# A Mamba-2 layer with a feed-forward layer: clamps, transposes, norms and the last scaling put elsewhere in the order of work

**Profile.** How to read it: one execution, slowest core, us unless ns; L and a number is a source line. 1 busy time by engine, 2 the same in 40 slices (tenths; PEclk the granted TensorE clock), 3 DMA queues, 4 the chain that set the end, 5 groups by cost and what they waited for, 6 DMA issues and landing times.

```text
span 1890.8 us, 27981 instructions
## 1 busy us (share of the span) xinstructions
PE 1809.1 (96%) x9906; PEld 1467.1 (78%) x9906; DVE 1373.0 (73%) x2141; ACT 1301.4 (69%) x2528; POOL 787.7 (42%) x611
## 2 busy tenths in 40 slices
PE   6878999999999999999999999999999998899997
PEld 5657888888878888787878787888888877677786
DVE  4677877787778778887787788868787878535423
ACT  4877778786868676867787687867777775333342
POOL 2322525343434343434444343444343424355453
PEclk9999999999999999999999999999999999999999
DMA  3335433343334343534352325243533353133342
GB/s 123 139 105 189 126 117 100 123 134 112 95 124 148 106 121 101 170 101 126 101 170 89 122 80 171 81 134 93 172 99 133 93 167 100 41 92 104 110 130 67
DMA packets 134105, 222.68 MB, mean 118 GB/s; under 512 B 11600, under 2 KB 65616, under 8 KB 125520
## 3 DMA queue, kind: packets, MB, share of 16 engines
q1 hardware_dynamic: 133968, 220.91, 37.2%
HBM read 215.62 MB, written 5.24 MB: 117 GB/s over the span
## 4 chain that ended last, share of the span: by engine, by line
PE 78%; ACT 11%; DVE 4%; issue 3%; POOL 2%; DMA 1%; SPq 0%; DVEq 0%; ACTq 0%; POOLq 0%
PE bank L1318 21%; PE bank L1320 20%; PE bank L1319 20%; ACT pm L679 5%; PE bank L1375 5%; PE bank L1385 4%; PE bank L1357 3%; PE bank L1367 3%; ACT sg L709 1%; ACT sw_h L610 1%; POOL yT_l L513 1%; ACT L665 1%; ACT x_ch L660 1%; DMA raw<-w_stream 1%; PE bank L1343 1%
## 5 line engine op out<-in xcount | busy, mean ns | idle before, releaser
L476 POOL TENSOR_TENSOR sw_l<-raw,sw_h 128x512 fp32r<-128x512 f32 x334 | 433.7, 1304 | 802.0 <-ACT sw_h L610 801.8
L1318 PE MATMUL bank<-xT_h,sw_h 128*128 128x512 f32 x1336 | 546.7, 409 | 9.5 <-DVE x_ch L992 3.9
L1320 PE MATMUL bank<-xT_l,sw_h 128*128 128x512 f32 x1336 | 524.2, 392 | 0.0
L1319 PE MATMUL bank<-xT_h,sw_l 128*128 128x512 f32 x1336 | 523.9, 392 | 0.0
L904 DVE SCALAR_TENSOR_TENSOR x_ch<-bank,cpar,x_ch 128x511 f32<-128x511 f32 (+2 forms) x384 | 286.8, 748 | 115.0 <-ACT x_ch L660 105.9
L679 ACT ACTIVATE pm<-pm,gs 128x128 f32<-128x128 f32 x1024 | 320.2, 394 | 0.0
L1318 PEld LDWEIGHTS bank<-xT_h,sw_h 128*128 128x128 f32 x1336 | 253.3, 190 | 72.8 <-issue 16.5
L1319 PEld LDWEIGHTS bank<-xT_h,sw_l 128*128 128x128 f32 x1336 | 253.4, 190 | 56.1 <-issue 6.9
L1320 PEld LDWEIGHTS bank<-xT_l,sw_h 128*128 128x128 f32 x1336 | 253.0, 189 | 55.3
L1318 PE MATMUL bank<-wo_h,yT_h 128*128 128x512 f32 x600 | 241.7, 403 | 16.5 <-POOL yT_l L513 12.7
L660 ACT ACTIVATE x_ch<-bank,cpar 128x512 f32<-128x512 f32 x128 | 99.3, 776 | 198.5 <-PE bank L1320 198.4
(11 more groups left out here) (114 smaller groups left out, 2530.0 us busy)
## 6 DMA issues: line engine op xcount, KB each, us to landing
raw<-w_stream SPq DMA_DIRECT2D x352, 256.0 KB, 4.8
pm<-css SPq DMA_DIRECT2D x64, 1024.0 KB, 4.8
ebc<-ecs SPq DMA_DIRECT2D x96, 256.0 KB, 4.9
raw<-f_stream SPq DMA_DIRECT2D x91, 256.0 KB, 2.8
acc<-x_in SPq DMA_DIRECT2D x8, 256.0 KB, 5.0
gsd<-acc SPq DMA_DIRECT2D x2, 1024.0 KB, 4.9
gs<-gsd SPq DMA_DIRECT2D x16, 128.0 KB, 4.5
x_ch<-x_in SPq DMA_DIRECT2D x8, 256.0 KB, 5.6
```

The source lines that it names most:

```text
L476: pool.tensor_tensor(sw_l[:, d, :], src, sw_h[:, d, :].bitcast(fp32), ALU.subtract).then_inc(s_lo, 1)
L1318: pe.matmul(to, lh, rh, start=first, stop=False)
L1319: pe.matmul(to, ll, rh, start=False, stop=False)
L1320: return pe.matmul(to, lh, rl, start=False, stop=last)
```

**Starting point.**

| what | value |
|---|---|
| median of 3 runs | 1897.21 us (1895.02 to 1898.83) |
| profiled execution, its own time | 1892.6 us |
| profiled execution, span | 1890.8 us |
| TensorE matmul busy | 1809.1 us (96%) |
| VectorE busy | 1373.0 us (73%) |
| ScalarE busy | 1301.4 us (69%) |
| GpSimd busy | 787.7 us (42%) |

**Task.**

```python
x = hidden_states                       # [2, 512, 512]
x = x + layernorm(mamba2(layernorm(x)))
x = x + layernorm(ffn(layernorm(x)))

def mamba2(x):                          # 128 heads of 64, 8 groups, state 128, chunks of 128 tokens
    gate, xBC, dt = split(x @ in_proj_w.T)
    X, B, C = split(silu(causal_conv4(xBC) + conv_b))
    dt = clip(softplus(dt + dt_bias), 1e-3, 100);  cs = cumsum(dt * A) within a chunk
    L = where(l >= s, exp(cs[l] - cs[s]), 0)
    y = ((C B^T) * L) @ (X dt) + exp(cs) * (C @ state) + D * X      # chunk by chunk
    y = rmsnorm_by_group(y * silu(gate)) * norm_w
    return y @ out_proj_w.T

def ffn(x):                             # every linear layer has a low-rank part of rank 16
    return lin2(silu(lin1(x)) * lin3(x))  # 512 -> 1376 -> 512
```

**Modification.** In the first period the clamps of the first chunk's decays go from ScalarE to VectorE. The transposes of x for chunks 1 to 3 of the first unit, and of chunk 1 of the last, with the products and scores that follow on VectorE, go behind the first slice of their step; they stood at the end of the step before, or ahead of the first slice. The first step-size products wait for the tokens' low halves one by one. In the last steps the first part of y is cast two slices after its gate, and the residual and norms of the first sequence come one or more slices later; those of the second come one or two tiles later. The last norm goes by halves, with the scaling on ScalarE. `LAST` is the step 17, `NU` is 16.

```diff
-        T_MID1 = 7
+        T_MID1 = 8
+        def behind(t, c):
+            return t == 1 and c > 0 or t == NU and c == 1
-        def ahead(c):
-            return c in (1, 2)
+        def ahead(t, c):
+            return c in (1, 2) and not behind(t, c)
...
 # GpSimd
-                if what == ("fin", 1):
-                    pool.wait_ge(s_nrm, NC)
-                elif n > 1:
+                if n > 1:
...
+            def last_scale(half):
+                n = NORMS["fin", 1] + half
+                at = slice(2 * half, 2 * half + 2)
+                pool.wait_ge(s_mv, NC * NORMS["fin", 1] - 2 + 2 * half)
+                if half == 0:
+                    pool.wait_ge(s_nrm, NC)
+                pool.tensor_scalar(lnr[:, 0, at], mv[:, at, 1], EPS, None, ALU.add).then_inc(s_lne, 1)
+                pool.wait_ge(s_lne, n)
+                pool.tensor_tensor(lnr[:, 1, at], lnr[:, 0, at], half_neg[:, 0:2], ALU.pow).then_inc(s_lnr, 1)
...
                         advance(ahead_of(s))
+                        if (t, c, n) == (LAST, 1, 1):
+                            y_low(w, 0, 0)
...
-                        y_low(w, a, 0)
+                        if (t, c) != (LAST, 2):
+                            y_low(w, a, 0)
                         y_low(w, a, 1)
...
                 for o in range(OT):
+                    advance(("aux", b, o))
                     if b and o == 1:
                         norm_scale(("fin", 0))
-                    advance(("aux", b, o))
...
-                    if b == 0 and o == 2:
+                    if b == 0 and o == 3:
                         norm_scale(("attn", 1))
-                    if b == 0 and o == 4:
+                    if b == 0 and o == 6:
                         norm_scale(("mid", 1))
                 advance(("w2", b, OT - 1))
-            norm_scale(("fin", 1))
-            for j in range(2):
-                pool.wait_ge(s_nrm, NC + j + 1)
-                pool.tensor_tensor(acc[:, 1, j, :], x_ch[:, 2, j, :], acc[:, 1, j, :], ALU.add).then_inc(s_finp, 1)
+            for half in range(2):
+                last_scale(half)
...
 # ScalarE
-                    act.activation(part, part, ACT.Exp, scale=-1.0).then_inc(s_exp, 1)
+                    act.activation(part, part, ACT.Exp, scale=1.0 if (u, c) == (0, 0) else -1.0).then_inc(s_exp, 1)
...
-                if a is not None:
-                    y_high(w, a, 0)
+                if a is not None and (t, c) != (LAST, 3):
+                    if (t, c) != (LAST, 2):
+                        y_high(w, a, 0)
                     y_high(w, a, 1)
...
                     advance(ahead_of(s))
+                    if (t, c, n) == (LAST, 1, 1):
+                        y_high(w, 0, 0)
...
             tap_first(4)
-            clamped(0, 0, 0)
             tap_first(5)
-            clamped(0, 0, 1)
+            conv_silu(0, 3)
             tap_first(6)
-            clamped(0, 0, 2)
-            clamped(0, 0, 3)
+            conv_silu(0, 4)
             decays(0, 0)
-            conv_silu(0, 3)
-            conv_silu(0, 4)
             tap_first(7)
...
             step(LAST, 2)
+            y_high(NU - 1, O_AT[3][0], 0)
+            y_high(NU - 1, O_AT[3][0], 1)
             for kt in range(KT):
                 token_high(("mid", 0), kt, xp_bank(("T", 0, kt)))
...
+            for j in range(NC):
+                act.wait_ge(s_less, 2 + j // 2)
+                act.activation(x_ch[:, 2, j, :], bank[3 + j][:], ACT.Identity, bias=less[:, j:j + 1], scale=lnr[:, 1, j:j + 1]).then_inc(s_scaled, 1)
...
 # VectorE, step(t, c)
-                    if not ahead(c):
+                    if not ahead(t, c) and not behind(t, c):
                         with_dt(v, c)
                         scores(v, c)
...
                         seen += 1
+                        if seen == 1 and behind(t, c):
+                            with_dt(v, c)
+                            scores(v, c)
...
-                        if seen == min(5, len(ring)) and v is not None:
+                        if seen == min(5, len(ring)) and v is not None and ahead(t, c + 1):
                             with_dt(v, c + 1)
                             scores(v, c + 1)
...
                     if len(ring) > 0:
                         taps(u, ring[0][2])
+                    if behind(t, c):
+                        with_dt(v, c)
+                        scores(v, c)
...
+            def first_clamps(half):
+                if half == 0:
+                    dve.wait_ge(s_cs[0], 16)
+                    dve.wait_ge(s_gs[0], 16)
+                for h in range(half * HH, (half + 1) * HH):
+                    last = dve.tensor_scalar(pm[:, 0, h, :], pm[:, 0, h, :], gs[:, 0, R_CS, h:h + 1], 0.0, ALU.subtract, ALU.min)
+                    if h % 4 == 3:
+                        last.then_inc(s_rel, 1)
...
             for k in range(2, CT):
                 taps(0, k)
+                if k == 5:
+                    first_clamps(0)
+                if k == 6:
+                    first_clamps(1)
...
+            def attn_scale(b):
+                normalise(("attn", b), lambda j: acc[:, b, j, :], lambda j: acc[:, b, j, :])
             def residual(b):
-                normalise(("attn", b), lambda j: acc[:, b, j, :], lambda j: acc[:, b, j, :])
...
                 if n == 3:
-                    residual(0)
+                    attn_scale(0)
             def tail1(n):
                 if n == 0:
+                    residual(0)
+                if n == 1:
                     mid_norm(0)
-                if n == 2:
+                if n == 3:
                     mid_out(0)
...
-            def final(b):
+            def final_scale(b):
                 stats(("fin", b), final_source(b))
...
+            def final_add(b, j):
+                dve.wait_ge(*((s_nrm, j + 1) if b == 0 else (s_scaled, j + 1)))
+                dve.tensor_tensor(acc[:, b, j, :], x_ch[:, 1 + b, j, :], acc[:, b, j, :], ALU.add).then_inc(s_fin, 1)
+            def last_part(half):
+                source = final_source(1)
+                n = NC * (NORMS["fin", 1] - 1)
+                for j in (2 * half, 2 * half + 1):
+                    dve.bn_stats(stat[:, j, :], source(j)).then_inc(s_bn, 1)
+                if half == 0:
+                    dve.wait_ge(s_lnr, NORMS["fin", 0])
+                for j in (2 * half, 2 * half + 1):
+                    dve.wait_ge(s_bn, n + j + 1)
+                    dve.bn_aggr(mv[:, j, :], stat[:, j, :]).then_inc(s_mv, 1)
+            def last_less(half):
+                at = slice(2 * half, 2 * half + 2)
+                dve.wait_ge(s_lnr, NORMS["fin", 1] + half)
+                dve.scalar_tensor_tensor(less[:, at], mv[:, at, 0], -1.0, lnr[:, 1, at], op0=ALU.mult, op1=ALU.mult).then_inc(s_less, 1)
...
                     hidden(b, o)
+                    if b == 1 and o == 0:
+                        for j in range(NC):
+                            final_add(0, j)
...
-                    if b == 0 and o == 3:
+                    if b == 0 and o == 4:
+                        attn_scale(1)
                         residual(1)
                         mid_norm(1)
-                    if b == 0 and o == 5:
+                    if b == 0 and o == 7:
                         mid_out(1)
...
-                final(b)
+                    final_scale(b)
+            last_part(0)
+            last_part(1)
+            last_less(0)
+            final_add(1, 0)
+            last_less(1)
+            for j in range(1, NC):
+                final_add(1, j)
...
 # TensorE
+                        if b == 0 and j == 0:
+                            pe.wait_ge(s_trl, kt + 1)
...
-                    if not ahead(c):
+                    if not ahead(t, c) and not behind(t, c):
                         turn_x(v, c, 0)
                         turn_x(v, c, 1)
...
                         seen += 1
+                        if seen == 1 and behind(t, c):
+                            turn_x(v, c, 0)
+                            turn_x(v, c, 1)
...
                         project(u, s[2])
+                        if n == 0 and behind(t, c):
+                            turn_x(v, c, 0)
+                            turn_x(v, c, 1)
...
-            pe.wait_ge(s_trl, KT)
             step_products(0)
```

More of the change, by code:

```diff
@@ L217, in build @@
         f_silu, f_g, f_hi, f_lo, f_down = sem("f_silu"), sem("f_g"), sem("f_hi"), sem("f_lo"), sem("f_down")
-        f_low2, f_w2, s_finp = sem("f_low2"), sem("f_w2"), sem("s_finp")
+        f_low2, f_w2, s_scaled = sem("f_low2"), sem("f_w2"), sem("s_scaled")
         n_tile = table((b, o) for b in range(BATCH) for o in range(OT))
@@ L260, in m_order @@
                         order += [("gram", v), ("btr", v)] if c == 0 else []
-                        order += [("xt", v, c, 0), ("xt", v, c, 1)] if not ahead(c) else []
+                        order += [("xt", v, c, 0), ("xt", v, c, 1)] if not ahead(t, c) else []
```

(12 more changed lines are left out.)

**Estimate beforehand.** TensorE, busy 96% of the span, was taken to bound the kernel, so waits removed at its two ends save time. Terms 4 + 2 + 1 + 7 + 3 + 4 + 2 = 23 us, less 6, gave 17 us: 1880 us, range 1869 to 1890.

**Outcome.** The kernel needs nearly the same time, 0.26% less.

The changed kernel takes 1889.57 us (median of 12 runs, 1887.40 to 1894.25) against 1894.68 us for the kernel before (12 runs); the ratio is 0.9974 with a 95% interval from 0.9964 to 0.9983, so it is faster by 5 us. The profiled execution took 1891.5 us with a span of 1889.7 us; it lies in the slower half of its kernel's runs and that of before among the fastest, so the two traces differ by 1.1 us where the medians differ by 5.1.

A forecast was written before the change was run, and what follows sets the result against it.

The forecast's parts named there:

- 7 us of waits: Last steps: casting y earlier and splitting norms should give 7 of TensorE's 9.9 us waiting for y and a gate.
- half clock: Both ends: some ten matmuls after gaps run at 0.43 us instead of 0.24; closing gaps gives 4 us in all.
- 4 for the clamps: First period: clamps on VectorE and two SiLUs ahead of the exponentials give back 4 us of TensorE's 4.4 us wait.
- 1 for the step-size products: First period: starting the step-size products by parts is worth about 1 us.
- 2 us for the transposes: First period: transposing behind the first slice saves 2 of TensorE's 3.8 us wait for the state copy.
- The feed-forward part: Placing norms later on GpSimd gives 3 us from the waits for w2's low halves and the up-weights.
- The end: Last norm: four scalings take 2.96 us on VectorE; in halves, with ScalarE scaling while VectorE adds, 2 us go.
- The 6 us taken off beforehand: Whole kernel: 6 us deducted for waits that come back one step later, because VectorE's work is only shifted.

**Why the prediction was wrong.**

The forecast was 1880 us, 17 us faster, with a range from 1869 to 1890. The kernel was faster by 5.1 us (1894.68 to 1889.57, ratio 0.9974), and by 10 us when timed again on another occasion (0.9944). The direction was right; the size was not.

**The main cause: the last unit's transposes, behind the first slice, cost 7 us, and the prediction had no term for them.** It priced this new place only in the first period. Put alone into the kernel before, the place in the last unit made it slower by 7 us (ratio 1.0037, 1.0024 to 1.0050); with that place alone taken back in the changed kernel, the stretch with the last unit's scan fell from 265.02 to 257.59 us. By the means of all traces that stretch is 5.4 us longer with the new place: 3.0 us of waits and 2.4 of slower matmuls. Before, VectorE made the scores right behind the copy of the state, while TensorE ran two gates. In the new place a gate's product and a low half of the output weights are ahead of them on VectorE: the product waits 3.93 us for a SiLU that stands behind ScalarE's exponentials and two table loads of 1.28 us, and the low half 1.38 us for weights. The scores end 11.5 us after the copy began instead of 4.7, and TensorE, done with its gates, waits 4.6 us for them. The 1.7 us wait for the copy that the change took away was the smaller one. One result does not fit a loss of this size: with this place and the order of the last steps both taken back, the time stayed where it was (1887.78 against 1887.33 us for the changed kernel beside it). Taken back alone it gave a ratio of 0.9933, which is 2 or 8 us below the changed kernel, as that is taken at 0.9944 or 0.9974. So what the place costs beside the other changes is open within these bounds.

**The last steps: 7 us of waits and 2 us of half clock were counted, 1.3 us came** (the new order alone: ratio 0.9993, 0.9983 to 1.0003; by the mean of the traces 3 us). The step that failed was to add up TensorE's waits for the gate (3.9 us) and for the low half of y (6.0 us) and to count 7 of these 9.9 as gone. Over all traces TensorE's idle time in these steps fell by 1.0 us (9.6 to 8.6). The gate's 3.9 us and 2.7 of the 6.0 hang on one chain of work on VectorE, and it stayed as long as it was. Another 2.6 hung on ScalarE, where the casts of y stood behind those of the transposed tokens (xT_h), as the chain that ended last shows before:

```profile
1652.00 0.59 ACT xT_h L765
...
1654.55 0.63 ACT yT_h L700
1655.24 1.28 POOL yT_l L513
```

These casts now come first and that wait is gone, but the squares come behind the tokens instead, and TensorE waits 1.5 us for their sums. VectorE's timeline in the changed kernel:

```profile
1625.85 3.02 DVE L1109 TENSOR_SCALAR acc<-acc,mv,lnr 128x512 f32<-128x512 f32 x4 [2.51 <-POOL lnr L533]
1628.79 0.68 DVE L1007 TENSOR_TENSOR x_ch<-bank,x_ch 128x512 f32<-128x512 f32 x1
1629.39 5.18 DVE L1212 TENSOR_TENSOR acc<-acc,x_ch 128x512 f32<-128x512 f32 x4
1634.50 0.68 DVE L1007 TENSOR_TENSOR x_ch<-bank,x_ch 128x512 f32<-128x512 f32 x1
1635.10 2.46 DVE L1099 BATCH_NORM_STATS2 stat<-acc 128x6 f32<-128x512 f32 x4
1637.48 0.36 DVE L1104 BATCH_NORM_AGGREGATE mv<-stat 128x2 f32<-128x6 f32 x4
1637.76 1.25 DVE L1007 TENSOR_TENSOR x_ch<-bank,x_ch 128x512 f32<-128x512 f32 x2
1639.30 2.89 DVE L1109 TENSOR_SCALAR x_ch<-acc,mv,lnr 128x512 f32<-128x512 f32 x4 [0.30 <-POOL lnr L533]
1642.12 1.92 DVE L1013 TENSOR_REDUCE ssum<-sg 128x128 f32<-128x1024 f32 x1
1645.26 1.95 DVE L1013 TENSOR_REDUCE ssum<-sg 128x128 f32<-128x1024 f32 x1 [1.22 <-ACT sg L720]
```

And the ends of the same chain before:

```profile
1622.94 3.02 DVE L1088 TENSOR_SCALAR acc<-acc,mv,lnr 128x512 f32<-128x512 f32 x4 [2.52 <-POOL lnr L534]
...
1642.67 2.02 DVE L998 TENSOR_REDUCE ssum<-sg 128x128 f32<-128x1024 f32 x1 [1.22 <-ACT sg L709]
```

From the first scaling to the second sum of squares the chain takes 21.75 us before (1622.94 to 1644.69, VectorE busy 18.39 of them) and 21.36 after (busy 19.84). The gaps in it shrank by 1.8 us, but the same additions and the same last scaling took 1.7 us longer (4.46 to 5.18 and 1.92 to 2.89). The new order lets the fifth gate through ahead of the residual, but the last gate still stands behind residual and statistics and ends at 1639.0, so the second half of y is 5.5 us late and the first sums of squares another 1.6. With 3.2 us of the additions left out that chain became 3.2 us shorter and the 5.5 us wait became 2.3. How much the order is worth is not fully settled: 1.3 us alone, 3 by the mean of the traces, 5.6 in one pair of traces; 9 it is not.

**Half clock: of 4 us that were to come back, 2 at either end, about 2.5 came in the mean, and in the first pair of traces it grew.** Windows of that pair, before (busy time of TensorE's matmuls and weight loads, VectorE, ScalarE and GpSimd, then the granted clock, the share of DMA and GB/s):

```profile
1620.00:1700.00 80.00, 70.43 (x305) 57.07 (x305) 38.05 (x57) 28.40 (x52) 41.03 (x37) 0.96 0.23 66
```

and after:

```profile
1620.00:1700.00 80.00, 71.09 (x300) 57.43 (x299) 40.80 (x63) 29.72 (x54) 37.94 (x33) 0.91 0.22 63
```

A mean of 0.91 over 80 us is 14 us at the lower level (1.2 of 2.4 GHz) against 6 us before, worked out as twice 0.09 and 0.04 of 80. But this differs between executions: over the last steps alone the granted clock was 0.87 to 0.94 in four traces with the old order and 0.89 to 0.94 in five with the new one. TensorE's busy time, which is longer where matmuls run at the lower level, fell there from 52.9 to 50.7 us in the mean, about the 2 us counted, though the two sets overlap. In the first period it fell by 0.3 us only (109.3 to 108.9), and in the last unit's stretch, where nothing was counted, it rose by 2.4.

**What came as forecast, and what did not.** The start gained 4.4 us (4.6 by the means of all traces) where 5 were counted, 4 for the clamps and 1 for the step-size products, but the shares were the other way round: over all traces the second projection starts 2.6 us earlier with the products changed (33.0 to 30.5 us), and from there to the first projection of unit 1, where the clamps act, the time fell by 2.0 us (42.2 to 40.2). The clamps gave less since the second exponential now waits 2.7 us for them on VectorE, and 3.0 of the 4.4 us wait stayed. In the first period, where 2 us for the transposes and 2 of half clock were counted, the first pair of traces (before and changed) differs by 0.2 us, the means of the three traces without the change and the six with it by 2.4 (131.1 to 128.7). The transposes' part of it came as counted: TensorE's idle time fell from 21.8 to 19.8 us, and with everything changed but the transposes of all steps it was 21.6. The times do not settle it, since that kernel was 2.9 us slower than the one with the last unit's transposes alone put back, inside both intervals. The feed-forward part gained 2.7 us (3 counted), in that pair of traces by the up-weights' wait (3.5 to 1.1 us) and by the clock (a mean of 0.99 before and 1.00 after from 1700 to 1880 us), and not by the wait for the low halves of w2, which grew from 3.8 to 4.7. The prediction put that wait down to norms on GpSimd, wrongly: ahead of the two low halves that TensorE waited for, GpSimd had been idle for 4.37 and 7.48 us, until ScalarE had cast the high half. No run took back this part alone. The end gained 2.4 us (2 counted): scaling and adding run on two engines in halves.

**The 6 us taken off beforehand, for waits that come back one step later,** were the right thought in the wrong size: the last unit and the last steps alone account for 5 to 7 us lost and some 6 to 8 not gained.

**What to carry to other kernels.**

Before a piece of work is moved behind another, list what the engine in the middle must now do first, and what that waits for: here TensorE's transposes took VectorE's scores along, behind a gate that hung on ScalarE's exponentials. Each place where the same edit acts needs a price of its own. Several waits of one engine in one stretch are not added up before it is known whether one chain of another engine causes them all; if that chain has hardly a gap, as here, less work on it is what helps.

**What the runs showed of the hardware.**

The residual's four additions of 128x512 took very different times. Their rows (duration in ns, minimum, median and maximum) in the changed kernel:

```profile
L1212 DVE TENSOR_TENSOR acc<-acc,x_ch x4: 678/1476/1779, 1629.4 to 1633.9; 128x512 f32<-128x512 f32 x4
```

and with 16 columns:

```profile
L1213 DVE TENSOR_TENSOR acc<-acc,x_ch x4: 163/412/1266, 1627.6 to 1629.5; 128x16 f32<-128x16 f32 x4
```

The shortest took 0.68 us and the longest 1.78, and GpSimd's subtractions beside them took 1.74 us where 1.29 is usual. An addition of 16 columns took up to 1.27 us. So leaving out 97% of the columns saved 3.2 of 5.2 us. The Trainium skill, "SBUF — State Buffer", section "Terms", says that VectorE and GpSimd share a pair of ports that one instruction holds to its end while the other is blocked; the rows here fit that, though no run took GpSimd's work away to show it.

The changed kernel's ratio to the kernel before was 0.9974 on one occasion and 0.9944 on another, each with an interval of about 0.001 either way; what moved it was not found. Here parts worth less than 0.3% could only be compared with a kernel that ran beside them.
